# Set-up by parts, five macro steps without a node step, and new orders within the steps of a two-layer graph kernel

**Trace summary.** The page is one execution under the profiler, slowest core; times in us unless marked ns, Lnnn a source line. Parts: engine busy times, 40 slices in busy tenths (PEclk is TensorE's granted clock), DMA queues, the critical chain, the costliest instruction groups (busy, mean ns, idle before and its releaser), DMA issues.

```text
span 1419.5 us, 27328 instructions
## 1 busy us (share of the span) xinstructions
PE 1288.2 (91%) x9226; PEld 1083.0 (76%) x9226; DVE 1074.2 (76%) x2101; ACT 882.8 (62%) x1815; POOL 980.3 (69%) x990
## 2 busy tenths in 40 slices
PE   0599999999999999699999999899999999999930
PEld 0378777787787878489989998688888888888820
DVE  2367777777777777578788887799999998888840
ACT  0266666666666666456666666577777777777720
POOL 1777777777777771177666661777777777777775
PEclk9999999999999999899999999999999999999975
DMA  6234544444445443357777775876777742333210
GB/s 121 59 85 103 121 105 115 100 115 113 100 108 121 100 115 79 91 133 189 192 190 186 183 187 143 185 175 171 178 174 177 180 110 84 101 96 97 90 61 18
DMA packets 299238, 179.36 MB, mean 126 GB/s; under 512 B 234940, under 2 KB 238350, under 8 KB 299048
## 3 DMA queue, kind: packets, MB, share of 16 engines
q1 hardware_dynamic: 265382, 146.37, 40.5%
q0 software_dynamic: 31360, 30.94, 10.6%
q10 hardware_dynamic: 2358, 0.30, 0.1%
HBM read 120.51 MB, written 60.01 MB: 127 GB/s over the span
## 4 chain that ended last, share of the span: by engine, by line
PE 70%; POOL 17%; issue 6%; ACTq 2%; DVE 1%; DMA 1%; POOLq 1%; ACT 1%; SPq 0%; DVEq 0%
POOL out_rows L660 13%; PE psF L697 10%; PE psM L697 9%; PE psE L697 7%; PE psM L690 6%; PE psG L735 4%; PE psG L697 4%; PE psF L711 4%; PE psF L690 3%; POOL er L604 3%; PE psM L765 3%; PE psM L758 3%; PE psM L756 3%; PE psM L766 3%; PE psE L785 3%
## 5 line engine op out<-in xcount | busy, mean ns | idle before, releaser
L604 POOL DMA_INDIRECT er<-in_x,edges x392 | 390.5, 996 | 146.3 <-issue 119.2
L604 POOL DMA_INDIRECT er<-x_rows,rows x196 | 186.7, 953 | 135.0 <-DVE rows L1424 55.8
L604 POOL DMA_INDIRECT er<-h_rows,rows x196 | 198.8, 1014 | 88.2 <-issue 59.4
L660 POOL DMA_INDIRECT out_rows<-held,edges x196 | 203.2, 1036 | 59.8 <-issue 59.2
L1366 DVE TENSOR_TENSOR_SCAN psM<-same,psM 64x512 f32<-64x512 f32 x98 | 124.2, 1268 | 16.5 <-ACT late L960 9.3
L697 PE MATMUL psM<-bd_c,held 128*128 128x128 f32 x784 | 125.0, 275 | 1.0 <-DVE held L1320 1.0
L697 PE MATMUL psF<-bd_u,f_U 128*128 128x128 f32 x640 | 125.0, 277 | 0.8 <-ACT f_U L972 0.8
L697 PE MATMUL psF<-bd_c,f_xT 128*128 128x128 f32 x640 | 124.7, 277 | 0.0
L697 PEld LDWEIGHTS psM<-bd_c,held 128*128 128x128 f32 x784 | 107.1, 192 | 8.7 <-DVE held L1320 5.1
L980 ACT ACTIVATE f_std<-f_var,eps_c 128x8 f32<-128x8 f32 x196 | 58.0, 296 | 86.3 <-DVE f_var L1308 84.7
L697 PEld LDWEIGHTS psF<-bd_u,f_U 128*128 128x128 f32 x640 | 99.3, 193 | 4.6 <-ACT f_U L972 2.6
(11 more groups left out here) (221 smaller groups left out, 3564.6 us busy)
## 6 DMA issues: line engine op xcount, KB each, us to landing
xd<-in_x SPq DMA_DIRECT2D x98, 256.0 KB
out_rows<-g_out SPq DMA_DIRECT2D x98, 256.0 KB
held<-src_line SPq DMA_DIRECT2D x49, 256.0 KB, 3.6
x_rows<-held SPq DMA_DIRECT2D x98, 128.0 KB
same<-same_line SPq DMA_DIRECT2D x98, 128.0 KB
inv<-inv_line SPq DMA_DIRECT2D x98, 128.0 KB
h_rows<-late SPq DMA_DIRECT2D x98, 128.0 KB
same<-same_line SPq DMA_DIRECT2D x49, 130.0 KB
```

Of the source, the lines that this page charges most:

```text
L604: pool.indirect_dma_start(into, None, table, bass.IndirectOffsetOnAxis(index, 0)).then_inc(s, 16)
L660: pool.indirect_dma_start(out, bass.IndirectOffsetOnAxis(edges[:, SIDX, t:t + 1], 0), held[:, t * H:(t + 1) * H], None, bounds_check=bound ...
```

**Old kernel.**

| | before |
|---|---|
| median of 3 runs | 1419.55 us (1417.87 to 1419.65) |
| the profiled execution | 1421.52 us, its span 1419.5 us |
| TensorE busy | 1288.2 us, 91% |
| VectorE / ScalarE / GpSimd busy | 1074.2 (76%) / 882.8 (62%) / 980.3 us (69%) |
| TensorE busy from 0 to 45 us | 3.16 us |
| TensorE busy from 70 to 345 us | 274.80 of 275 us |
| TensorE busy from 564 to 611 us (stage 1 to stage 2) | 31.24 of 47 us |
| TensorE busy from 1350 us to the end | 10.83 us |
| GpSimd's first gather | 29.17 us |
| GpSimd's wait for stage 1's transposes (`psM`) | 25.0 us in 18 waits |
| last vector operation of the last node step | 1367.50 us |

**Task.**

```python
# layer 0, then a residual and a layer norm
messages = relu(concat([x[dst], x[src], edge_attr]) @ W_m1 + b_m1) @ W_m2 + b_m2
aggregated = segment_sum(messages, dst)
updated = relu(concat([x, aggregated]) @ W_u1 + b_u1) @ W_u2 + b_u2
x = layernorm(x + layernorm(x + updated) * gamma + beta)
# layer 1 (sage_conv twice), then a residual and a layer norm
h = relu(x @ W_self1 + mean_over_edges(x[src], dst) @ W_neigh1 + b1)
o = h @ W_self2 + mean_over_edges(h[src], dst) @ W_neigh2 + b2
out = layernorm(x + o)
```

**Modification.** Four things are done at once. (1) The set-up is split. The loads that node steps need come first, with a semaphore of their own, then those that the edge work needs; the five bias vectors that were loaded into columns are loaded as rows and turned by one transpose; the first eight tiles of `src` and `dst` go through a small transpose of their own (`early`), so that gathers need not wait for the full index work; one tile is gathered before the test for order is read and gathered again should the edges be out of order. Lookup tables are built after the first node steps. (2) Two node steps, not one, lead before stage 1 (`M1 = 2`). (3) Five macro steps (3, 11, 15 in stage 1; 33, 39 in stage 2) hold no node step, and five more node steps run after stage 3. (4) The order of calls within a macro step is laid out anew on each engine, and repeated calls that did nothing are dropped.

```diff
-    M1 = 1
+    M1 = 2
     M2 = M1 + -(-NCH // K1) + 1
...
-    END = ND + 9
-    assert M4 <= ND
-
-    F_WIDE, G_WIDE = M3, M4 - 2
+
+    WITHOUT = (3, 11, 15, 33, 39)
+
+    def node_step(m):
+        return m - sum(k <= m for k in WITHOUT)
+
+    END = ND + len(WITHOUT) + 9
+
+    F_WIDE, G_WIDE = node_step(M3), node_step(M4) - 2
+    assert G_WIDE < ND
...
+    EARLY = 8
...
+            sp.dma_start(early_raw[0:EARLY, :], src[0:EARLY * P].rearrange("(t p) -> t p", p=P)).then_inc(early_in, 16)
+            sp.dma_start(early_raw[EARLY:, :], dst[0:EARLY * P].rearrange("(t p) -> t p", p=P)).then_inc(early_in, 16)
...
-            pool.wait_ge(flag_ready, 1)
+            def x_rows(t, s):
+                at = [early[:, k * EARLY + t:k * EARLY + t + 1] if t < EARLY else edges[:, kind, t:t + 1]
+                      for k, kind in enumerate((SRC, DSTG))]
+                v = halves(er[:, t // TC % RING])
+                gather(v[:, t % TC, 0], x, at[0], s)
+                gather(v[:, t % TC, 1], x, at[1], s)
+
+            pool.wait_ge(early_step, E_READY)
+            x_rows(0, er_in[0])
+            pool.wait_ge(falls_step, L_FLAG)
...
-            pool.wait_ge(edges_ready, 1)
-            for c in range(NCH):
-                v = halves(er[:, c % RING])
-                wait(pool, m_T_ps, count(c - RING))
-                for t in range(c * TC, (c + 1) * TC):
-                    gather(v[:, t % TC, 0], x, edges[:, SRC, t:t + 1], er_in[c % RING])
-                    gather(v[:, t % TC, 1], x, edges[:, DSTG, t:t + 1], er_in[c % RING])
+            for t in range(1, NT):
+                if t == EARLY:
+                    pool.wait_ge(index_step, I_READY)
+                if t % TC == 0:
+                    wait(pool, m_T_ps, count(t // TC - RING))
+                x_rows(t, er_in[t // TC % RING])
...
+            pe.wait_ge(early_step, E_ROWS)
+            tr(psE[1][:, 0:2 * EARLY], early_f[:, :], ident[0:2 * EARLY, 0:2 * EARLY]).then_inc(early_step, 1)
+            pe.wait_ge(falls_step, L_LANES)
+            tr(psE[0][:, 0:P], falls_lane[:, :], ident[:, :]).then_inc(falls_step, 1)
+            pe.wait_ge(dense_step, D_ROWS)
+            tr(psF[0][:, 0:6], vec_rows[:, :, :].rearrange("r h f -> r (h f)"), ident[0:6, 0:6]).then_inc(dense_step, 1)
+            pe.wait_ge(dense_step, D_COLS)
+            pe.wait_ge(dense_w_in, 16 * 13)
+            pe.wait_ge(zeroed, 2)
+            mm(psF[1][:, 0:1], bd_u1[:, :], bu2_c, start=True, stop=True).then_inc(dense_step, 1)
+            pe.wait_ge(index_step, I_ROWS)
...
+            pe.wait_ge(dense_step, D_READY)
+
+            def edge_weights():
+                pe.wait_ge(edge_w_in, 16 * 13)
...
+            begin(0)
+            edge_weights()
+            for m in range(1, M1):
                 begin(m)
...
+            for i, v in enumerate((b_u1, b_1, b_u2, beta, gamma, b_m1)):
+                act.dma_start(vec_rows[i:i + 1, 0, :], one_line(v)).then_inc(dense_w_in, 16)
+            act.dma_start(cen[:, CB2], b_2.partition_broadcast(P)).then_inc(dense_w_in, 16)
             act.wait_ge(zeroed, 1)
             for lo in (0, H):
...
-                for into, v in ((bu1_c, b_u1), (b1_c, b_1), (bu2_c, b_u2), (beta_c, beta), (gam_c, gamma)):
-                    act.dma_start(into[lo:lo + H, :], col(v)).then_inc(weights_in, 16)
...
-            act.wait_ge(weights_in, 16 * 34)
-            act.wait_ge(setup_dve, 1)
...
+            act.wait_ge(dense_step, D_READY)
```

The calls in the orders change like this one of stage 2 on VectorE (node steps by `node_step`, no call at a far older index):

```diff
             def stage2(m):
                 c = K2 * (m - M2)
-                edge(q_scan, c - 6)
-                dense(g_var_, m - 3)
-                dense(f_sum, m - 1)
+                dense(g_rec, node_step(m - 3))
+                dense(g_scale, node_step(m - 3))
+                dense(f_sum, node_step(m - 1))
                 edge(q_scan, c + 1)
                 edge(q_mean_, c + 1)
-                dense(g_rec, m - 3)
-                dense(f_var2_, m - 1)
-                dense(g_scale, m - 3)
...
```

More of the change, by code:

```diff
@@ L144, in build_gnn @@
         cen = sb("cen", [P, 4, H])
+        CU2, CS2, CB2, CL2 = range(4)
         cmean = sb("cmean", [P, 4])
[L146 to L150, removed]
+        vec_rows, vecs = sb("vec_rows", [6, 2, H]), sb("vecs", [P, 6])
+        bu1_c, b1_c, bu2_c, beta_c, gam_c, bm1_c = (vecs[:, i:i + 1] for i in range(6))
+        bm1x_c, bu1x_c, rest_c = sb("bm1x_c", [H + 1, 1]), sb("bu1x_c", [P, 1]), sb("rest_c", [P, 1])
         eps_c = sb("eps_c", [P, 1])
-        gam_c = sb("gam_c", [P, 1])
         brow = sb("brow", [96, H])
@@ L335, in _ @@
             NP_ = EP - E
[L336 to L356, removed]
+            sp.dma_start(one_line(dst_line[0:1]), zpad[0:1, 1:2]).then_inc(lines_in, 16)
+            sp.dma_start(dst_line[E + 1:EP + 2].rearrange("(n a) -> n a", a=1), zpad[0:NP_ + 1, 1:2]).then_inc(lines_in, 16)
+            sp.dma_start(src_line[E:EP].rearrange("(n a) -> n a", a=1), zpad[0:NP_, 0:1]).then_inc(lines_in, 16)
+            sp.dma_start(ea_rows[E:EP, :], padding[0:NP_, 0:EF].bitcast(F32)).then_inc(lines_in, 16)
+            dense, edge = in_turn(ND), in_turn(NCH)
             def dense_rows(dram, s):
@@ L450, in load_tl @@
                 load_lines(t_k(c), c, line_in[t_k(c) % 3])
-            sp.wait_ge(rowf_ready, 1)
+            dense(load_x, 1)
+            sp.wait_ge(lines_in, 16 * 6)
+            sp.wait_ge(ordered, ORDERED)
+            line = lambda ap: ap.rearrange("(a q p) -> q a p", a=2, p=P)
+            for n, s in enumerate((src_line[0:EP], dst_line[1:EP + 1], dst_line[0:EP], dst_line[2:EP + 2])):
+                sp.dma_start(raw[:, n], line(s)).then_inc(raw_in, 16)
+            sp.wait_ge(index_step, I_ROWS)
             sp.dma_start(line(same_line), rowf[:, 3]).then_inc(same_out, 16)
             sp.dma_start(line(src1_line), rowf[:, 4]).then_inc(same_out, 16)
+            blocks = lambda at, n: dst_line[at:at + n * LR].rearrange("(q j) -> q j", j=LR)
+            sp.wait_ge(zeroed, 2)
+            for n, (own, before) in enumerate(((l_dst, l_dstb), (l_next, l_nextb))):
+                sp.dma_start(own[:, :, :], dst_line[1 + n:1 + n + EP].rearrange("(a q j) -> q a j", a=2, j=LR)).then_inc(blocks_in, 16)
+                sp.dma_start(before[1:LQ, 0], blocks(1 + n, LQ - 1)).then_inc(blocks_in, 16)
+                sp.dma_start(before[:, 1], blocks(1 + n + (LQ - 1) * LR, LQ)).then_inc(blocks_in, 16)
             sp.wait_ge(attrs_in, 16)
-            sp.wait_ge(zeroed, 1)
-            dense, edge = in_turn(ND), in_turn(NCH)
-            dense(load_x, 1)
+            sp.wait_ge(zeroed, 3)
             sp.wait_ge(same_out, 32)
@@ L463, in _ @@
                 edge(load_same, c)
+            with nc.allow_non_contiguous_dma(reason="one number for each edge chunk"):
+                sp.dma_start(last_dst[:, :], dst_line[1:EP + 1].rearrange("(c n) -> n c", n=EC)[EC - 1:EC, :]).then_inc(blocks_in, 16)
             def begin(m):
-                dense(load_x, m + 2)
+                dense(store_o, node_step(m - 3))
+                dense(load_x, node_step(m + 2))
             def stage1(m):
                 c = K1 * (m - M1)
-                edge(store_x1, c - 4)
+                edge(load_same, c)
+                edge(store_cnt, c - 2)
+                edge(store_x1, c - 3)
+                edge(load_ea, c + 3)
+                edge(load_same, c + 1)
+                edge(load_ea, c + 2)
+                edge(load_src, c + 1)
+                dense(load_x, node_step(m + 1))
+                dense(store_o, node_step(m - 3))
@@ L498, in stage3 @@
+                edge(store_h1, c - 2)
+                dense(store_o, node_step(m - 3))
+                edge(load_ql, c + 1)
+                dense(load_x, node_step(m + 2))
             def stage3(m):
                 c = K3 * (m - M3)
+                edge(load_tl, c + 1)
+                edge(load_tx, c)
+                dense(load_x, node_step(m + 2))
+                edge(load_tl, c)
                 edge(load_h1, c + 2)
-                edge(load_tx, c - 5)
-                edge(load_tl, c - 5)
@@ L503, in stage3 @@
[L503 to L507, removed]
+                edge(load_tx, c - 1)
+                dense(store_o, node_step(m - 3))
             def rest(m):
-                dense(load_x, m + 2)
-                dense(store_o, m - 3)
+                dense(load_x, node_step(m + 2))
+                dense(store_o, node_step(m - 3))
             for m in range(M1):
@@ L675, in _ @@
[L675 to L683, removed]
@@ L684, in _ @@
-            pe.wait_ge(w_comb_sb, 1)
-            pe.wait_ge(setup_dve, 1)
-            pe.wait_ge(edges_ready, 1)
+                    last = tr(psM[kind][:, a * TA:(a + 1) * TA], rowf[:, kind, a], ident[0:TA, 0:TA])
+            last.then_inc(index_step, 1)
+            pe.wait_ge(dense_step, D_READY)
+            def edge_weights():
+                pe.wait_ge(edge_w_in, 16 * 13)
+                pe.wait_ge(early_step, E_READY)
```

(158 more changed lines are left out.)

513 lines of the change are left out of this document (226 added, 287 removed).

**After the run.** The kernel now needs 1.5% less time.

| | before | after |
|---|---|---|
| median, both in the same runs | 1418.71 us (1417.75 to 1419.65) | 1398.86 us (1397.25 to 1399.32) |
| span of the profiled execution | 1419.5 us | 1396.6 us |

The ratio is 0.9854, with a 95% interval of 0.9842 to 0.9866. The kernel is 20 us faster; 49 us were forecast, and the measured time lies above the range.

A forecast was written before the change was run, and what follows sets the result against it. TensorE was taken to bound the kernel up to the scatter, GpSimd close behind, and GpSimd alone the scatter. 1419.5 - 33 (node steps) - 18 (set-up) = 1368 us, plus 2 for collisions: 1370 us, range 1356 to 1389.

The forecast's parts named there:

- The kernel ends by GpSimd's scatter: End of the kernel: the scatter is GpSimd's alone, from 1147.8 to 1409.4 us; by GpSimd the new end is 1368 us.
- TensorE's node work would meet the end of the scatter and cost 2 us: Last scatter chunk: node work ends near 1344 us plus 9 to land, the chunk starts near 1354; 2 us added for collisions.
- Five node steps of 6.66 us are 33 us taken from the path: Stages 1 and 2: five node steps, 6.66 us of TensorE each, leave the bound part and go under the scatter, 33 us.
- Set-up gains 18 us, and nothing stands against it: Start: lighter loads put the first matmul at about 30 us, not 48.25; 18 us gained, some perhaps taken back by edge weights.
- a way to no gain: Stage 1 falls to the gathers' pace, the ring evens out nothing, set-up delays edge work: 1421 us; slower given 0.03.

**Why the prediction was wrong.**

**The main cause.** The five macro steps without a node step are what made the kernel faster: alone in the kernel before they gave 18.5 us (1400.6 us), and put back in the changed kernel they cost 23.0 us (1421.9 us). The rest of the change, from which 18 us were forecast, brought no gain: with a node step in every macro step it is 2.8 us slower than the kernel before (ratio 1.002, interval 1.001 to 1.003). The runs split that rest into two parts that cancel. With the omissions, the new set-up and the new orders, but one leading node step in place of two, the kernel took 1386.65 us, 14.0 us less than with the omissions alone; the second leading node step then cost 12.2 us (1398.86 us). So where 33 + 18 = 51 us were forecast, 18.5 + 14.0 - 12.2 = 20 us came: the omissions gave 14.5 us less, set-up and orders 4 us less, and 12.2 us had no term in the sum.

**The kernel ends by GpSimd's scatter: right.** The scatter starts 23.9 us earlier and takes the same time to the end, 272.7 us against 271.7. No wait is seen between its DMAs.

**TensorE's node work would meet the end of the scatter and cost 2 us: wrong, with little effect.** Its last matmul ends at 1363.6 us, where 1344 us had been forecast, its last store is issued at 1367.2 us, and the last chunk's scatter starts at 1382.6 us, without a wait. With the five omissions alone in the kernel before the margin was smaller: last matmul over at 1377.0 us, last chunk's scatter at 1384.4 us, no wait there either. So the 2 us for a collision met nothing.

**Five node steps of 6.66 us are 33 us taken from the path: too high by 10 us.** In stage 1 the steady part shows 6.3 us for one, in stage 2 it is 4.3 us. In the shortened steps of stage 2 (11.27 us with a node step) TensorE has gaps, 1.3 us in two waits that the timeline shows; the longer one, 0.97 us, ends when VectorE has done its scans and the first multiplication behind them, whose result the next matmuls read. The rest of the difference is not located. The pace of the gathers, 9.95 us for eight, is near, but TensorE waited for none of them there. In stage 1 the lead of GpSimd pays for the omissions: the last chunk's transposes came 15.2 us after its last gather's start before, and 4.3 us after the change. In the kernel before with nothing but the omissions TensorE waits 3.5 us for rows behind the third, and so not all three are paid in full. And the change also adds a node step ahead of stage 1, so that only four fewer stand ahead of the scatter. The next paragraph has its price.

**Set-up gains 18 us, and nothing stands against it: wrong, this is the step that failed most.** The second leading node step was put at nothing and cost 12.2 us. What set-up and orders gained without it, 14.0 us, came mostly by another way than the one forecast, by the gathers: between the two kernels with one leading step the last gather of stage 1 starts 8.6 us earlier (525.8 us against 534.4), and TensorE waits for its rows in both, while chunk 3 starts only 2.4 us earlier (77.1 us against 79.5). In the changed kernel the first node step did start 13.8 us earlier (34.4 us, forecast 30). But what counts is when the edge chunks start, as the scatter waits for them. Chunk 0 came 2.6 us later and chunk 3 11.0 us later (at the same time and 6.8 us later in the trace with a node step in every macro step). The forecast had named this as a way to no gain, that the moved set-up delays the edge work as much as it advances the node work, with a chance of a few per cent. Three things ate the gain, and each was tried alone on the chip:

- The second leading node step stands ahead of chunk 0 in TensorE's order. With one leading step the kernel took 1386.65 us, 12.2 us less than with two. That is more than 6.66 us, and the trace shows why: matmuls run at the slow rate there (granted clock 0.50 from 48 to 60 us), with gaps for ScalarE and VectorE, and from its first matmul to chunk 0 it takes 60.7 - 48.1 = 12.6 us.
- VectorE builds the lookup tables ahead of chunk 0's scan. TensorE waits 4.1 us for the scan, and the matmuls behind the wait run at the slow rate. With the scan ahead of the tables the kernel took 1390.93 us, 7.9 us less.
- TensorE's order has the six index transposes ahead of the first node step, though the node step's weights were ready at about 20 us; they wait for two rounds of DMA until 33.4 us. With them behind the node step it started at 18.6 us and the kernel took 1388.98 us, 9.9 us less.

They are single undoings, of the changed kernel each time, and were not run together. In full they can hardly add up: with each of them TensorE already waits for the gathered rows of stage 1's last chunk (2.3 us with one leading step, 0.4 and 0.5 us with the other two), so behind the first saving the end of stage 1 hangs on the gathers. How much would be left is open. The new orders were not run alone. In the steady parts a full macro step takes what it took (31.33 and 11.27 us against 31.4 and 11.27). But with a node step everywhere the changed kernel takes 1058.7 us from chunk 3 to the scatter, the kernel before 1066.2 us, and this makes up for what chunks 0 to 3 lost (30.2 us against 23.5); the new orders and the earlier gathers are both in these 7.5 us, and which it is stays open.

**The rate of TensorE was missing from the sum.** The forecast priced moved matmuls by rows of the steady part, where pairs of 128x128 start 0.22 us apart; at the start, from 40 to 44 us, from 57 to 60 us and again from 74 to 78 us, they are 0.42 to 0.43 us apart, so work that is moved there costs nearly double. The granted clock was 0.50, the lower of its two levels, from 48 to 60 us and 0.62 on average from 71 to 80 us. The Trainium skill says in "TensorE: Matmul & The Clock Gate", Part 1, that the clock gate has two states, 1.2 GHz for an engine that was idle and 2.4 GHz for a busy one; the trace agrees, with 0.43 and 0.22 us for the same pair. Keeping the engine busy only beforehand did not help: with 90 filler matmuls ahead of it, the first four transposes were fast (0.60 us in place of 1.06), but after waits of 2.1 and 0.8 us for ScalarE the slow rate was back, and the kernel took 1405.36 us, mostly as the filler ran 7.6 us too long.

**What to carry to other kernels.**

An earlier first instruction is no gain by itself: follow the work that the end waits for (here the first edge chunks), and read in each engine's order what now stands ahead of it, be it a wait for data that comes late or work that could be done behind. When work is taken out of a loop, price it in every stage by what the other engines leave: a node step of 6.66 us was worth 6.3 us in stage 1 and 4.3 us in stage 2, where TensorE then waited for VectorE, and the lead over a second engine pays for only so many omissions (two of three in stage 1 of the kernel before). A part of a change that looks like its main saving is worth a run by itself: here all of the diff but the omissions could have been left out for 1.7 us, though without its second leading node step that part is worth 14.0 us, and three single edits to it were worth 8 to 12 us each.

**What the runs showed of the hardware.**

A wait of TensorE can cost more than its length: the 4.1 us for the scan were followed by 9 us at a mean granted clock of 0.62 (36 matmuls where 61 fitted before), and taking 3.4 us of the wait away saved 6.2 us between the same two chunks. The recorded clock is not to be trusted alone at the start: from 40 to 44 us the trace of the changed kernel has a granted clock of 1.00, and from 54 to 58 us that of the kernel before, though in both stretches pairs start 0.43 us apart, twice the 0.22 us of later ones. So the spacing of the matmuls was used beside it.
